# A six-sweep graph kernel on one core: the first block loaded and turned first, x turned in pairs with products on row halves, u turned by transposes, diagonal blocks grouped

## The edit

- The first adj block is the first load; the loads of weights that the start doesn't need are issued by ScalarE later, inside the first stage, after it has made one small copy at the start. PE turns block 0 before it turns `diag` and x, and block 1 between the products of the first two x blocks.
- x is turned two tiles of 64 features at a time: one transpose of 128 x 128 puts the even tile on partitions 0 to 63 and the odd one on 64 to 127. The products with the weights then alternate between the row halves, with weights held in both, and the results go to two banks. In the sweeps ScalarE first copies the new x next to each other (`x_close`).
- u is turned back by four transposes, and VectorE adds the two halves as it copies them (`reduce_sum`), where before a matmul with two stacked identities did both.
- In sweeps 1 to 4 the diagonal blocks of later rows are done two at a time and not one before each row's last block. What belongs to the other half of `part` is copied by `keep_both` at a row's turn, and the diagonal's sum is added by `add_own` later.

```diff
-        xw = ps_t[2][:, :].rearrange("p (t f) -> p t f", t=TB)
-
-        x_in_turned = [x_turned, part[0:F, 0:BLK]]
-        xw_in = ps_u[1][:, 0:TB * F].rearrange("p (t f) -> p t f", t=TB)
+        xw = [ps_t[2][:, 0:HT * P].rearrange("p (t f) -> p t f", t=HT),
+              ps_t[3][:, HT * P:TB * P].rearrange("p (t f) -> p t f", t=HT)]
+
+        x_in_turned = [u_turned[:, 0:HT * P], part[:, 0:HT * P]]
+        xw_even = ps_u[1][:, 0:HT * F].rearrange("p (t f) -> p t f", t=HT)
+        xw_odd = [ps[:, HT * P:HT * P + HT * F].rearrange("p (t f) -> p t f", t=HT) for ps in ps_h]
...
-                for c in range(head + 1):
-                    for r in range(c, head + 1):
-                        blocks += [(s, r, c, BEGIN)]
-                        if r == c:
-                            then("keep", s, r)
-                    if c > 0:
-                        blocks += [(s, head + 1, c - 1, BOTH)]
-                blocks += [(s, head + 1, head, BOTH)]
-                then("turn", s, head + 1, mid)
-                for r in range(head + 2, NB - 1):
-                    blocks += [(s, r, q, BOTH) for q in range(r - 1)] + [(s, r - 1, r - 1, BEGIN)]
-                    then("keep", s, r - 1)
+                def diagonal(rows):
+                    for r in rows:
+                        blocks.append((s, r, r, BEGIN))
+                        then("keep", s, r)
+
+                for c in range(head):
+                    diagonal([c])
+                    blocks += [(s, r, c, BEGIN) for r in range(c + 1, head + 1)]
+                late = [head]
+                for r in range(head + 1, NB):
+                    blocks += [(s, r, q, BOTH) for q in range(r - 1)]
+                    if r % 2 == 1 and head + 2 < r < NB - 1:
+                        diagonal(late)
+                        late = []
                     blocks += [(s, r, r - 1, BOTH)]
                     then("turn", s, r, mid)
-
-                r = NB - 1
-                blocks += [(s, r, q, BOTH) for q in range(r - 1)]
-                for q in (r - 1, r) if s in SLOW_ENDS else (r, r - 1):
-                    if q == r:
-                        blocks += [(s, r - 1, r - 1, BEGIN)]
-                        then("keep", s, r - 1)
-                    else:
-                        blocks += [(s, r, q, BOTH)]
-                        then("turn", s, r, mid)
+                    late.append(r)
+                diagonal(late[:-1])
...
-            sp.dma_start(rows[:, 0:2 * TB, :], x_rows[:, 0:2 * TB, :]).then_inc(x_first_loaded, 16)
-            for dst, src in ((par[:, 0, :], par_u.partition_broadcast(P)),
-                             (par[:, 1, :], par_i.partition_broadcast(P)), (w0[:, 1, :], w_i)):
-                sp.dma_start(dst, src).then_inc(consts_loaded, 16)
...
+                if n == 0:
+                    sp.dma_start(rows[:, 0:2 * TB, :], x_rows[:, 0:2 * TB, :]).then_inc(x_first_loaded, 16)
+                    sp.dma_start(par[:, 0, :], par_u.partition_broadcast(P)).then_inc(par_loaded, 16)
+                    sp.dma_start(par[:, 1, :], par_i.partition_broadcast(P)).then_inc(par_loaded, 16)
                 if n == 1:
                     sp.dma_start(rows[:, 2 * TB:NT, :], x_rows[:, 2 * TB:NT, :]).then_inc(x_loaded, 16)
+                    for h in range(2):
+                        sp.dma_start(w0[half(h), 1, :], w_i).then_inc(x_loaded, 16)
...
-            act.wait_ge(nat_loaded[0], 16)
-            for k, v in enumerate((gamma, beta, l2_b, l3_b)):
-                const(vec[:, k, :], v.partition_broadcast(P), weights_loaded)
...
+            act.wait_ge(ident_ready, 2)
+            nc.scalar.activation(first_copy[:, :], ident[:, 0:1], ACT.Copy)
...
+                if n == NB + 1:
+                    load_rows_of_l0()
+                if n == NB + 5:
+                    load_x_weights()
+                if n == NB + 9:
+                    load_turn_weights()
...
+                parts = half(s - 1) if (s, r) in in_both else slice(0, P)
+                nc.scalar.activation(part[parts, i * BLK:(i + 1) * BLK], ps_own[s == 0][r % 2][parts, :],
                                      ACT.Copy).then_inc(own_copied, 1)
...
-                        if (s, r) > (BASES[0], 0):
+                        m = NB * (s - BASES[0]) + r
+                        act.wait_ge(rows_ready, NB * s + r + 1)
+                        nc.scalar.activation(x_close[:, :, :],
+                                             vectors[:, at(s, r) * TB:(at(s, r) + 1) * TB, s % 2, :],
+                                             ACT.Copy).then_inc(x_closed, 1)
+                        if m > 0:
                             act.wait_ge(xw_ready, NB * s + r)
                         act.wait_ge(xt_ready, NB * s + r + 1)
-                        nc.scalar.activation(x_turned, ps_xt[0:F, :], ACT.Copy).then_inc(xt_copied, 1)
+                        nc.scalar.activation(u_turned[:, 0:HT * P], ps_xt[:, 0:HT * P], ACT.Copy)\
+                            .then_inc(xt_copied, 1)
...
             def turn_x_in(i):
-                if i > 1:
-                    pe.wait_ge(xt_copied, i - 1)
-                    pe.wait_ge(x_loaded, 16)
-                for t in range(TB):
-                    mm = pe.transpose(ps_h[i % 2][0:F, t * P:(t + 1) * P], rows[:, i * TB + t, :], ident[:, :])
+                if i < 2:
+                    pe.wait_ge(x_first_loaded, 16)
+                else:
+                    pe.wait_ge(x_loaded, 16 * N_X_LOADS)
+                    pe.wait_ge(xw_used, i - 1)
+                for u in range(HT):
+                    mm = pe.transpose(ps_h[i % 2][:, u * P:(u + 1) * P],
+                                      rows[:, i * TB + 2 * u:i * TB + 2 * u + 2, :].rearrange("p t f -> p (t f)"),
+                                      ident[:, :])
                 mm.then_inc(xt_ready, 1)
...
-                    mm = pe.matmul(xw_in[:, t, :], x_in_turned[i % 2][:, t * P:(t + 1) * P],
-                                   w0[:, int(i >= UB), :], start=True, stop=True)
+                    xw_t = (xw_even if t % 2 == 0 else xw_odd[i % 2])[:, t // 2, :]
+                    mm = pe.matmul(xw_t, x_in_turned[i % 2][half(t), t // 2 * P:(t // 2 + 1) * P],
+                                   w0[half(t), int(i >= UB), :], start=True, stop=True)
...
-                    mm = pe.matmul(back[j % 2][:, t, :], u_turned[:, t * P:(t + 1) * P], ident2[:, :],
-                                   start=True, stop=True)
+                    mm = pe.transpose(ps_u[j % 2][:, t * P:(t + 1) * P], u_turned[:, t * P:(t + 1) * P], ident[:, :])
                 mm.then_inc(u_back, 1)
...
+            turn_block(0)
+            turn_diag()
             turn_x_in(0)
             turn_x_in(1)
             times_w(0)
+            turn_block(1)
             times_w(1)
+            turn_x_in(2)
+            turn_x_in(3)
             for p in range(COLUMN):
-                for n in (2 * p, 2 * p + 1):
+                for n in (2 * p, 2 * p + 1) if p > 0 else ():
                     turn_block(n)
...
             def turn_x(s, r):
 
-                pe.wait_ge(rows_ready, NB * s + r + 1)
-
-                if (s, r) > (BASES[0], 0):
+                m = NB * (s - BASES[0]) + r
+                pe.wait_ge(x_closed, m + 1)
+                if m > 0:
                     pe.wait_ge(xt_copied, NB * s + r)
-                for t in range(TB):
-                    mm = pe.transpose(ps_xt[0:F, t * P:(t + 1) * P], vectors[:, at(s, r) * TB + t, s % 2, :],
-                                      ident[:, :])
+                    pe.wait_ge(xw_used, NB * s + r)
+                else:
+                    pe.wait_ge(own_copied, NB)
+                for u in range(HT):
+                    mm = pe.transpose(ps_xt[:, u * P:(u + 1) * P],
+                                      x_close[:, 2 * u:2 * u + 2, :].rearrange("p t f -> p (t f)"), ident[:, :])
                 mm.then_inc(xt_ready, 1)
 
             def times_x(s, r):
                 pe.wait_ge(xt_copied, NB * s + r + 1)
-                if (s, r) > (BASES[0], 0):
-
-                    pe.wait_ge(xw_used, NB * s + r)
-                else:
-
-                    pe.wait_ge(own_copied, NB)
                 weights = w2x[:, :, :].rearrange("p k f -> p (k f)") if s == 1 else w3x[:, 0, :]
                 for t in range(TB):
-                    mm = pe.matmul(xw[:, t, 0:(2 if s == 1 else 1) * F], x_turned[:, t * P:(t + 1) * P],
-                                   weights, start=True, stop=True)
+                    mm = pe.matmul(xw[t % 2][:, t // 2, 0:(2 if s == 1 else 1) * F],
+                                   u_turned[half(t), t // 2 * P:(t // 2 + 1) * P],
+                                   weights[half(t)], start=True, stop=True)
                 mm.then_inc(xw_ready, 1)
...
+                        n_added = n_kept(s, r - 2) if r > 1 else n_kept(s - 1, NB - 2 + r)
+                        if n_added > 0:
```

(112 more changed lines are left out.)

## What the kernel has to compute

```python
e  = x + par[0]*par[1] * (diag[:, None] * x @ W)         # users (2048 rows) and items with their own W, par, diag
h  = adj @ (adj.T @ e)
x  = LN(x + LN(h)*gamma + beta + x)
Ax = adj @ x
x  = LN(x + 1 - 0.1*x - 0.01*sum(x*Ax, axis=1, keepdims=True))
z  = concat([x, (adj @ x + x) / max(rowsum(adj) + 1, 1)], axis=1) @ W2 + b2
x  = LN(x + relu(z) / max(norm(relu(z)), 1e-12))
t1 = adj @ x;  t2 = 2*adj@t1 - x;  t3 = 2*adj@t2 - t1
x  = LN(x + x@W3[0] + t1@W3[1] + t2@W3[2] + t3@W3[3] + b3)
```

## Where the time went without the edit

| | |
|---|---|
| median of three runs | 1575.63 us (1575.17 to 1578.74) |
| profiled execution: its own time / span of its trace | 1574.93 / 1572.6 us |
| PE busy / weight loads (overlap PE) | 1530.4 us (97%) / 725.5 us (46%) |
| VectorE / ScalarE / GpSimd busy | 577.9 (37%) / 245.6 (16%) / 61.6 us (4%) |
| DMA | 518.97 MB, mean 330 GB/s |
| longest kinds of PE waits | for VectorE's additions into `part` (L968, L979) 13 us in 11 waits; for a constant at the start 5.9; for ScalarE's evacuation 2.9 |

### Its profile

How to read it: one execution, slowest core, us unless ns; L and a number is a source line. 1 busy time by engine, 2 the same in 40 slices (tenths; PEclk the granted TensorE clock), 3 DMA queues, 4 the chain that set the end, 5 groups by cost and what they waited for, 6 DMA issues and landing times.

```text
span 1572.6 us, 17550 instructions
## 1 busy us (share of the span) xinstructions
PE 1530.4 (97%) x6698; PEld 725.5 (46%) x6698; DVE 577.9 (37%) x1165; ACT 245.6 (16%) x471; POOL 61.6 (4%) x66
## 2 busy tenths in 40 slices
PE   7999999999999989999999899998999999999998
PEld 5655555555555533334444345443444444444333
DVE  4655554555555567333322433222110010010322
ACT  2433434334334310000000000000000000000000
POOL 0000000000000012100000111000000000000010
PEclk9999999999999999999999999999999999999999
DMA  9999999999999879999787397786288868888896
GB/s 320 409 411 392 383 398 383 383 388 392 386 380 395 342 299 407 421 421 355 272 298 284 130 354 257 287 295 224 101 310 314 311 219 347 309 309 315 339 404 254
DMA packets 118594, 518.97 MB, mean 330 GB/s; under 512 B 16204, under 2 KB 17268, under 8 KB 68468
## 3 DMA queue, kind: packets, MB, share of 16 engines
q1 hardware_dynamic: 102432, 412.66, 71.0%
q10 hardware_dynamic: 16084, 105.23, 16.0%
HBM read 411.69 MB, written 106.17 MB: 329 GB/s over the span
## 4 chain that ended last, share of the span: by engine, by line
issue 99%; POOLq 0%; POOL 0%; DVE 0%
POOL power_out L402 0%; POOLq L400 0%; POOLq L402 0%; DVE rows L817 0%; POOL ident L395 0%; POOLq L397 0%; POOL ident L397 0%; POOLq L1018 0%
## 5 line engine op out<-in xcount | busy, mean ns | idle before, releaser
L656 PE MATMUL ps_u<-blk,vectors 128*128 128x512 f32 (+1 forms) x2000 | 742.5, 597 | 5.4 <-DVE part L979 3.6
L656 PEld LDWEIGHTS ps_u<-blk,vectors 128*128 128x128 f32 (+1 forms) x2000 | 294.5, 173 | 403.3 <-issue 398.8
L440 ACT ACTIVATE blk<-ps_turn 128x512 f32<-128x512 f32 x400 | 202.7, 605 | 331.3 <-PE ps_turn L498 331.0
L528 PE MATMUL ps_h<-blk,u_rows 128*64 128x512 f32 x720 | 164.4, 599 | 0.0
L749 DVE TENSOR_REDUCE row_part<-blk 128x4 f32<-128x2048 f32 x68 | 152.3, 2278 | 0.4
L498 PE MATMUL ps_turn<-ident,blk 128*128 128x128 f32 x1088 | 129.7, 278 | 2.9 <-ACT blk L440 2.9
L498 PEld LDWEIGHTS ps_turn<-ident,blk 128*128 128x128 f32 x1088 | 121.5, 144 | 23.1 <-issue 22.6
L979 DVE TENSOR_TENSOR part<-part,ps_u 64x512 f32<-64x512 f32 x28 | 19.2, 686 | 294.1 <-ACT part L453 294.0
L733 DVE TENSOR_TENSOR part<-part,ps_h 128x512 f32<-128x512 f32 x80 | 55.0, 687 | 195.8 <-PE ps_h L528 195.8
L510 PE MATMUL ps_u<-blk,e 128*64 128x512 f32 x544 | 123.4, 593 | 0.0
L402 POOL TENSOR_TENSOR power_out<-power_in,minus_half 128x4 f32<-128x4 f32 x60 | 60.9, 1015 | 1507.2 <-DVEq L779 1507.2
(11 more groups left out here) (92 smaller groups left out, 566.1 us busy)
## 6 DMA issues: line engine op xcount, KB each, us to landing
blk<-a_transposed SPq DMA_DIRECT2D x291, 1024.0 KB, 5.3
a_transposed<-blk ACTq DMA_DIRECT2D x100, 1024.0 KB, 9.2
blk<-in_adj SPq DMA_DIRECT2D x68, 1024.0 KB, 13.1
nat_far<-in_adj SPq DMA_DIRECT2D x32, 1024.0 KB, 13.1
out<-rows SPq DMA_DIRECT2D x10, 128.0 KB, 3.5
rows<-in_x SPq DMA_DIRECT2D x1, 256.0 KB, 3.0
wide<-in_L_gnn_weight ACTq DMA_DIRECT2D x4, 16.0 KB, 6.1
vec<-in_L_gnn_ln_gamma ACTq DMA_DIRECT2D x1, 32.0 KB, 7.4
```

The lines of the kernel that those rows point to most:

```text
L440: nc.scalar.activation(blk[:, n % RING, t, :], ps_t[t][:, :], ACT.Copy)\
L528: mm = pe.matmul(ps_h[n % 2][half(t), :], u_rows[:, t, :], blk[:, n % RING, t, :], start=t < 2, stop=t >= TB - 2)
L656: mm = pe.matmul(acc, left, tiles[:, t, :], start=first, stop=last)
```

## Forecast, written ahead of the run

The prediction took the matrix engine (PE) to bound the kernel, busy 1530.4 of 1572.6 us, unless transfers become the limit. Its terms, 6 + 8 + 7 + 5 + 2 - 4 = 24 us, gave 1552 us, range 1538 to 1567.

## Timing with the edit

Faster: a run takes 1.4% less time than it did.

The changed kernel takes 1553.54 us (median; before 1576.64 us in the same comparison). The ratio is 0.9861 with a 95% interval of 0.9847 to 0.9876, so it is faster by about 22 us.

A forecast was written before the change was run, and what follows sets the result against it.

The forecast's parts named there:

- x 5: First stage's part of two terms over 30 turns of x: turning in pairs, 8 us, and products on row halves, 7 us.
- The start: Start of the first stage: with the first block loaded first and weights later, first products come about 6 us earlier.
- Transfers: First stage while x is turned: transfers at 411 GB/s turn part of the gain into waiting for blocks, about 4 us back.
- Turning x in pairs: First stage and two later sweeps: two transposes per turn, 0.60 to about 0.33 us, 30 times 0.27 is 8 us.
- Row halves: Products behind each turn of x: alternating halves may run side by side, 0.5 us each, 15 in all or nothing; counted 7.
- u turned back by four transposes and not eight passes: First stage, turning u back: 1.10 us becomes 0.60, ten times 0.5 is 5 us.
- Diagonals: Four sweeps: a visit to a diagonal costs some 0.15 us, so halving the visits gives 2 us.
- the strongest way to lose: Five sweep ends: additional sums add some 4 us wait each, halves don't overlap, transfers take first stage's gain: 1583 us; slower 0.05.

## Looking back

### Why the prediction was right

Forecast were 1552 us and measured 1553.5. That the two are so close is in part luck: one error of about 6 us and one of about 4 us the other way cancel. By stage, with the forecast's terms shared out (10 of the 30 turns and products of x are in the first stage, 20 in sweeps 1 and 2) and the gains between the profiled executions, which are 20.2 us apart:

| stretch | forecast, us | measured, us |
|---|---|---|
| up to the first turn of u (start 6, x 5, transfers -4) | 7 | 1.1 |
| nine more columns of blocks, u turned back in each | 5 (ten turns) | 4.3 |
| sweeps 1 and 2 (x 10, diagonals 1) | 11 | 10.2 |
| sweeps 3 and 4 (diagonals alone) | 1 | 4.9 |

**Main cause.** The change takes about 28 us of work from the matrix engine (PE busy 1530.4 to 1502.7 us), which bounds the kernel nearly everywhere, and about 8 us of that come back as waiting (PE stood still for 42.2 us before and 49.7 after). With the products kept on one row half alone the kernel took 1562.4 us, 8.6 us more than the changed one; with u turned back by products alone 1559.7 us, 5.9 us more (4.1 us between the first and the last column by the traces). In the sweeps that have only the new order of diagonals (3 and 4) the traces are 2.4 and 2.5 us shorter than before.

**The start, forecast at 6 us: no gain seen.** This step failed. It took an earlier first product for an earlier end of the stage. With the old start put back the kernel took 1553.0 us, the same. The first product with block 0 then began at 26.63 us and not at 21.24, but u was turned back for the first time at 70.60 and 70.55 us. Transfers run at about 410 GB/s in both from 30 us on, as they did before, and in both PE comes to wait for an adj block before that point (1.18 and 2.54 us).

**Transfers, forecast to take back 4 us: about 7 came back, and not by waiting alone.** The start brought 3.0 us (24.24 us before, 21.24 after, for the first product), and the six turns of x and eight groups of products between there and the first turn of u 6 x 0.22 + 8 x 0.44 = 4.8 us. Of these 7.8 us 1.1 are left at the first turn of u. Only 2.5 of the 6.7 us lost are the wait for a block itself. Most of the rest is PE at a lower clock behind its two waits: the first product took 3.68 us in place of 1.94 (granted clock 0.50 from 20 to 25 us), and the 16 transposes behind the wait for the block 3.37 in place of 1.97 (0.56 from 60 to 63 us). The mechanism was named in the prediction, but its size was not drawn from it: in the first 70 us the DMA engines were busy for a share of 1.00 before the change (359 GB/s) and of 0.98 after it (363), so the x stage had hardly any room to become shorter. The clock was not in the sum at all.

**Turning x in pairs, forecast at 8 us: 1 to 3.** The piece was sized well (0.60 to 0.38 us, 0.22 saved where 0.27 was forecast), but of the 10 turns of the first stage no gain is seen. With each turn done with twice the transposes the kernel took 1555.0 us, 1.2 us more; in its trace about 2.7 of the 4.4 us of the 20 turns in the sweeps remained.

**Row halves, counted at 7 of a possible 15 us: 8.6.** The doubt was whether two products on different row halves run side by side. They do: pairs start 0.01 us apart and a group of four takes 0.59 us in place of 1.03. The 30 groups have 30 x 0.44 = 13 us; 8.6 were lost when all products were kept on one half, 6.8 of them in the sweeps (of 20 x 0.44 = 8.8). The Trainium skill ("TensorE: Matmul & The Clock Gate", Part 3) says that small products in different row groups run concurrently, and that a weight load overlaps running products when its row group differs. The trace agrees for the pairs: at 34.46 us the weight loads of both halves start together, and their products 0.01 us apart.

**u turned back by four transposes and not eight passes, forecast at 5 us: 4 to 6.** Right in mechanism and size: with the products put back each further column took 0.45 us more, in a stage that PE bounds once x is done.

**Diagonals, forecast at 2 us: about 5 in the sweeps 3 and 4 alone.** A diagonal block among dense ones (those below the diagonal) costs PE more than its own eight passes; the forecast put this visit at 0.15 us. The term was mis-sized, since the prediction read one side of a visit. The whole of it shows from one row's turn to the next in sweep 3. Before, with a lone diagonal among 56 dense passes:

```profile
1195.08 19.05 PE L656 MATMUL ps_u<-blk,vectors 128*128 128x512 f32 x44
1214.06 1.94 PE L656 MATMUL ps_h<-blk,vectors 128*64 128x512 f32 x8
...
1221.18 1.05 PE L582 MATMUL ps_turn<-wide,part 128*128 128x128 f32 x8
```

After, with two diagonals together:

```profile
1176.76 19.05 PE L689 MATMUL ps_u<-blk,vectors 128*128 128x512 f32 x44
1195.74 3.65 PE L689 MATMUL ps_h<-blk,vectors 128*64 128x512 f32 x16
...
1204.58 1.05 PE L614 MATMUL ps_turn<-wide,part 128*128 128x128 f32 x8
```

That is 26.10 us with one diagonal and 27.82 with two, so the second adds 1.72 us. At the pace of dense blocks (after the change, 64 passes in 27.47 us from 1205.47 us on) 56 passes take 24.04 us, so the lone one adds 2.06 us. The difference, 0.34 us, is the price of a visit; grouping saves four visits per sweep. With every diagonal visited by itself sweeps 3 and 4 became 1.75 us longer each, about 0.44 us per visit saved. Of the rest of the 2.4 us, 0.68 are a wait at the end of the sweep that is gone. What the grouping is worth in sweeps 1 and 2 no run shows by itself. The Trainium skill ("TensorEngine Tiling (Array Packing)", Key Properties) says that a change of the tiling mode drains the engine; dense blocks use all 128 columns and diagonals two halves of 64. The 0.34 us per visit would fit that, though no run here shows the drain itself.

**A wait that nobody had counted.** The prediction saw the strongest way to lose in VectorE's additional sums. PE's waits ahead of the sweeps' products did not grow from them (11.8 us before, 9.2 after, whatever they waited for). The new waits stand ahead of seven turns of x in the sweeps, 6.6 us in all, since the turned x and the odd products now share a bank and PE must wait until VectorE has read the last products. That this sharing is the cause is read from the order of waits in the code and the profile's releaser; no run took it away.

### What to carry to other kernels

Before you count a saving in a stage, ask which stream sets the end of that stage: work taken from the busy engine while the transfers run at their full rate is paid back as a wait for the next block, even if the engine showed no wait before (here 6.7 of 7.8 us came back, and more of it as slower work behind the waits than as waiting). Follow a saving to a later fixed point of the order (here the first turn of u, and the turns at the heads of the sweeps) and compare the two traces there, not at the place of the edit. An undoing that changes where the last work of a stage stands tests something else as well, so read it in the stretches where only the one thing differs.

### What the runs showed of the hardware

- Behind a wait of 3.63 us for a weight at 20 us, the eight passes of the first product took 3.68 us in place of 1.94, and the window from 20 to 30 us has a granted clock of 0.69 (0.50 up to 25 us), where 1.00 is the 2.4 GHz level and 0.50 the 1.2 GHz one; from 30 to 60 us it is 1.00 again. So the earlier start cost twice, once by the wait and once by the clock. (Before, a wait of 2.94 us was also followed by 0.50, from 20 to 22 us.) The Trainium skill ("TensorE: Matmul & The Clock Gate", Part 1) has the idle engine fall to 1.2 GHz. The doubled time agrees.
- Two traces of the same work can differ by the clock alone. At the end of sweep 2 PE waited 3.29 us in the changed kernel and 3.28 us with the old start put back, which differs from it in the first stage alone. Behind the wait the granted clock was 0.50 in the one (1082 to 1085 us; four passes in 1.98 us) and 1.00 in the other (1.08 us), and sweep 2 took 207.6 and 205.1 us.
- A transpose of 128 x 128 and one of 128 x 64 take PE the same time here (four take 0.66 and 0.60 us), so turning two narrow tiles at once halves the cost (a turn of x takes 0.21 us to the next start, at 30.32 us, in place of 0.44, at 31.84 us before).
- Whatever was issued right behind the rest of x was held up, large or small: on the queue of the first loads, the issue of the two 16 KB weights right behind the rest of x (1 MB in rows of 256 bytes) took 9.39 us, and the third adj block was issued at 15.74 us. In the kernel before, the third and fourth blocks stood right behind it, and their issue took 9.31 us from 5.14 us on; with the old start put back it took 8.64 us.
